# Low parts of six transposed tiles by a TensorE product and a ScalarE copy, in a graph network block

**Trace summary.** The page is one execution under the profiler, slowest core; times in us unless marked ns, Lnnn a source line. Parts: engine busy times, 40 slices in busy tenths (PEclk is TensorE's granted clock), DMA queues, the critical chain, the costliest instruction groups (busy, mean ns, idle before and its releaser), DMA issues.

```text
span 129.2 us, 3368 instructions
## 1 busy us (share of the span) xinstructions
PE 109.4 (85%) x1375; PEld 89.3 (69%) x1375; DVE 103.1 (80%) x199; ACT 59.2 (46%) x208; POOL 7.0 (5%) x27
## 2 busy tenths in 40 slices
PE   0269993999979988999999999999999999998300
PEld 0257773788857867888798887988879888576200
DVE  0999989957999999979999999999991488012590
ACT  5599378479430894258064460553605533200000
POOL 7208300000000000000000000000000000000000
PEclk9999998699999999999999999999999999999965
DMA  4999329995000007100000000000000000000097
GB/s 92 386 395 347 102 69 328 366 395 197 0 0 0 5 0 256 74 0 5 0 5 0 0 5 0 3 8 0 5 0 0 8 0 5 0 5 5 0 372 278
DMA packets 6219, 11.99 MB, mean 93 GB/s; under 512 B 421, under 2 KB 805, under 8 KB 6202
## 3 DMA queue, kind: packets, MB, share of 16 engines
q1 hardware_dynamic: 6010, 11.17, 24.0%
q0 software_dynamic: 192, 0.59, 1.5%
HBM read 9.66 MB, written 2.10 MB: 91 GB/s over the span
## 4 chain that ended last, share of the span: by engine, by line
PE 66%; DVE 23%; issue 3%; ACT 2%; DMA 2%; DVEq 1%
PE ps_a L886 13%; PE ps_g L903 12%; PE ps_g L905 12%; PE ps_g L904 12%; PE ps_g L836 9%; DVE oh_lo L405 4%; DVE words L450 4%; DVE xn L629 3%; PE ps_m L1016 2%; DVE h0t_lo L337 2%; DVE sup_lo L342 2%; DMA dst_flat<-in_dst_dram 2%; PE ps_m L830 1%; DVE below L310 1%; ACT h0t_hi L653 1%
## 5 line engine op out<-in xcount | busy, mean ns | idle before, releaser
L405 DVE TENSOR_TENSOR oh_lo<-iota,pairs 128x3072 f16<-128x3072 f16 x16 | 28.0, 1751 | 2.2 <-ACT pairs L671 1.0
L903 PE MATMUL ps_g<-sup_hi,at_hi 128*128 128x512 f32 x64 | 25.9, 404 | 0.0
L905 PE MATMUL ps_g<-sup_hi,at_lo 128*128 128x512 f32 x64 | 25.3, 396 | 0.0
L904 PE MATMUL ps_g<-sup_lo,at_hi 128*128 128x512 f32 x64 | 25.3, 395 | 0.0
L886 PEld LDWEIGHTS ps_a<-words,oh_lo 128*128 128x128 f16 x768 | 20.5, 96 | 3.5 <-issue 3.5
L886 PE MATMUL ps_a<-words,oh_lo 128*128 128x48 f16 (+1 forms) x768 | 21.4, 184 | 0.8 <-DVE words L450 0.8
L681 ACT ACTIVATE at_hi<-ps_a 128x128 fp32r<-128x128 f32 x64 | 16.7, 293 | 8.3 <-PE ps_a L886 8.3
L700 ACT ACTIVATE h<-ps_g,w_unscale 128x512 f32<-128x512 f32 x8 | 5.5, 688 | 24.4 <-PE ps_g L905 24.4
L450 DVE TENSOR_TENSOR words<-oh_se,w_de 128x1536 f16<-128x1536 f16 x16 | 15.2, 948 | 0.0
L681 ACT ACTIVATION_READ_ACCUMULATOR at_hi<-ps_a 128x1 f32 x64 | 14.4, 224 | 0.0
L905 PEld LDWEIGHTS ps_g<-sup_hi,at_lo 128*128 128x128 f32 x64 | 12.0, 188 | 2.9
(11 more groups left out here) (147 smaller groups left out, 135.0 us busy)
## 6 DMA issues: line engine op xcount, KB each, us to landing
w_gW<-in_L_gnn_gW_dram SPq DMA_DIRECT2D x3, 1024.0 KB, 5.3
xn<-in_x_dram SPq DMA_DIRECT2D x4, 512.0 KB, 6.8
out_dram<-xn SPq DMA_DIRECT2D x8, 256.0 KB, 2.4
w_W<-in_L_gnn_W_dram SPq DMA_DIRECT2D x2, 512.0 KB, 5.1
w_W<-in_L_gnn_W_dram SPq DMA_DIRECT2D x1, 1024.0 KB
w_W<-in_L_gnn_gWs_dram SPq DMA_DIRECT2D x1, 1024.0 KB, 13.1
b_sb<-in_L_gnn_b_dram SPq DMA_DIRECT2D x1, 256.0 KB, 8.2
dst_flat<-in_dst_dram SPq DMA_DIRECT2D x1, 132.0 KB, 2.2
```

What stands on the lines that cost most here:

```text
L405: v.tensor_tensor(oh_lo[:, b].rearrange("p c (k two) -> p c k two", two=2), in_pairs(iota_16[:, :]).broadcast_to([P, HC, P // 2, 2]), cols ...
L903: mm(o, at_hi[:, par, s, :], sup_hi[:, s, :], start=False, stop=False, skip_group_check=True)
L904: mm(o, at_hi[:, par, s, :], sup_lo[:, s, :], start=False, stop=False, skip_group_check=True)
L905: last = mm(o, at_lo[:, par, s, :], sup_hi[:, s, :], start=False, stop=s == MT - 1, skip_group_check=True)
```

**Starting point.**

- time, median of 3 runs: 130.95 us (129.99 to 131.89)
- the profiled execution's own time: 131.1 us
- its span: 129.2 us
- busy in the span: PE 109.4 us (85%), DVE 103.1 us (80%), ACT 59.2 us (46%)
- 19.2 to 21.9 us: PE busy 0.58 us, DVE 2.53, ACT 2.56; granted clock 0.91
- 21.9 to 25.2 us: PE busy 3.30 us, DVE 3.16, ACT 1.78; granted clock 0.56
- 25.2 to 29.8 us: PE busy 4.60 us, DVE 2.34, ACT 3.10; granted clock 1.00
- 29.8 to 40.0 us: PE busy 9.52 us, DVE 10.17, ACT 5.11; granted clock 1.00
- 40.0 to 50.0 us: PE busy 9.19 us, DVE 10.00, ACT 5.70; granted clock 1.00

**Reference program.**

```python
def gcn(h, W, b, act):
    support = h @ W                                   # 1024x512 @ 512x512
    msg = adj_vals[:, None] * support[src]            # 33792 edges
    agg = jax.ops.segment_sum(msg, dst, num_segments=N)
    return act(agg + b)
h = jnp.maximum(_layernorm(x, axis=-1), 0.0)
h = gcn(h, W0, b0, jax.nn.relu)
h = gcn(h, W1, b1, lambda x: x)
...
g = jax.nn.sigmoid(pooled)[graph_ids]
z = jax.nn.relu(g @ gW1 + gb1)
z = jax.nn.relu(z @ gW2 + gb2)
z = jax.nn.relu(z @ gW3 + gb3)
return x + z + (g @ gWs + gbs)
```

**Modification.** For tiles 2 to 7 the low part of the transposed tile is made in another way. TensorE adds the product of minus the identity (neg_r) and h0t_hi onto the bank that still holds the transpose (take_h0t), and ScalarE copies the bank out as h0t_lo (h0t_rest). VectorE's subtraction stays for tiles 0 and 1 only. The transposes are written as matmuls with is_transpose, so that the bank stays open for the added product. On TensorE the product for tile 2 comes behind the transposes of the edge sources, that for tile 3 behind the product of the range check, and each of the others ahead of the support tile of its number or, for tile 7, ahead of build 0. The waits follow: a new semaphore s_h0tk counts these products and s_h0tlo_act the copies.

```diff
@@ VectorE
             def h0t_low(m):
                 dve.wait_ge(s_h0thi, m + 1)
-                if m >= 2:
-                    dve.wait_ge(s_supp, m - 1)
                 v.tensor_tensor(h0t_lo[:, m % 2, :], ps_m[:, m % 2, :], h0t_hi[:, m % 2, :].bitcast(F32),
                                 ALU.subtract).then_inc(s_h0tlo, 1)
...
             sup_low(0)
-            h0t_low(2)
             weight_scale()
             edge_sources()
             sup_low(1)
-            h0t_low(3)
             edge_destinations()
             edge_weights()
...
             inverse_root(1)
-            h0t_low(4)
             sup_low(2)
...
                 sup_low(3)
-                h0t_low(5)
                 onehot_lo(1, 1, False)
                 factors(0)
                 sup_low(4)
-                h0t_low(6)
                 weighted(0, 0)
-                h0t_low(7)
                 sup_low(5)
@@ ScalarE
+            def h0t_rest(m):
+                act.wait_ge(s_h0tk, m - 1)
+                a.activation(h0t_lo[:, m % 2, :], ps_m[:, m % 2, :], ACT.Copy).then_inc(s_h0tlo_act, 1)
...
             h0t_out(2)
             sup_high(0)
+            h0t_rest(2)
             normalise(4)
             squares(6, 2, 7)
             sup_high(1)
             h0t_out(3)
             normalise(5)
             edge_values(0)
+            h0t_rest(3)
             edge_values(1)
             root(1)
             h0t_out(4)
             sup_high(2)
+            h0t_rest(4)
             edge_values(2)
             edge_values(3)
             normalise(6)
             sup_high(3)
             h0t_out(5)
             edge_values(4)
+            h0t_rest(5)
             normalise(7)
             sup_high(4)
             h0t_out(6)
+            h0t_rest(6)
             sup_high(5)
             h0t_out(7)
+            h0t_rest(7)
             sup_high(6)
@@ TensorE
             def transpose_h0(m):
                 pe.wait_ge(s_h0, m + 1)
-                if m >= 2:
+                if 2 <= m < 4:
                     pe.wait_ge(s_h0tlo, m - 1)
+                elif m >= 4:
+                    pe.wait_ge(s_h0tlo_act, m - 3)
                 for f in range(FT):
-                    last = nc.tensor.transpose(ps_m[:, m % 2, f * P:(f + 1) * P], h0[:, m % 2, f * P:(f + 1) * P],
-                                               ident[:, :])
+                    last = mm(ps_m[:, m % 2, f * P:(f + 1) * P], h0[:, m % 2, f * P:(f + 1) * P], ident[:, :],
+                              start=f == 0, stop=f == FT - 1, is_transpose=True, skip_group_check=True)
                 last.then_inc(s_h0tp, 1)
...
+            def take_h0t(m):
+                pe.wait_ge(s_neg, 1)
+                pe.wait_ge(s_h0thi, m + 1)
+                mm(ps_m[:, m % 2, :], neg_r[:, :], h0t_hi[:, m % 2, :], start=False, stop=True,
+                   skip_group_check=True).then_inc(s_h0tk, 1)
+
             def support_low(m):
-                pe.wait_ge(s_h0tlo, m + 1)
+                if m < 2:
+                    pe.wait_ge(s_h0tlo, m + 1)
+                else:
+                    pe.wait_ge(s_h0tlo_act, m - 1)
                 products(m, h0t_lo, w0_hi)
...
             transpose_h0(3)
             transpose_edges(S_LO)
             transpose_edges(S_HI)
+            take_h0t(2)
             support(2)
             transpose_h0(4)
             for r in (D_LO, W_HI, W_LO):
                 transpose_edges(r)
             pe.wait_ge(s_range, 1)
             mm(ps_a[:, 1, 1, 0:1], ones_16[:, :], in_range[:, :], start=True, stop=True).then_inc(s_okcnt, 1)
+            take_h0t(3)
             support(3)
             transpose_h0(5)
+            take_h0t(4)
             support(4)
             transpose_h0(6)
+            take_h0t(5)
             support(5)
             transpose_h0(7)
+            take_h0t(6)
             support_high(6)
             support_low(6)
+            take_h0t(7)
             pe.wait_ge(s_flag, 1)
```

More of the change, by code:

```diff
@@ L200, in gnn_block @@
             "s_onehot", "s_wk", "s_built", "s_taken", "s_atlo", "s_atlo_act", "s_c"))
-        s_sums, s_var, s_std, s_rstd, s_mean, s_h0, s_h0tp, s_h0thi, s_h0tlo = (sem(k) for k in (
-            "s_sums", "s_var", "s_std", "s_rstd", "s_mean", "s_h0", "s_h0tp", "s_h0thi", "s_h0tlo"))
+        s_sums, s_var, s_std, s_rstd, s_mean, s_h0, s_h0tp, s_h0thi, s_h0tk, s_h0tlo = (sem(k) for k in (
+            "s_sums", "s_var", "s_std", "s_rstd", "s_mean", "s_h0", "s_h0tp", "s_h0thi", "s_h0tk", "s_h0tlo"))
+        s_h0tlo_act = sem("s_h0tlo_act")
         s_w0hi, s_w0lo, s_supp, s_suphi, s_suplo = (sem(k) for k in (
@@ L578, in _ @@
                 for m in range(3, MT):
-                    if m + 2 < MT:
-                        h0t_low(m + 2)
                     sup_low(m)
```

**After the run.** Change in run time: +3.7%.

The changed kernel took 136.58 us (median of 4 runs, 134.70 to 136.93) against 131.20 us for the kernel before (129.99 to 131.89): a ratio of 1.037, 95% interval 1.0255 to 1.0485, so it is slower. The ratio compares the means of the fast executions: it leaves out the changed kernel's slow one of 136.93 us and takes in a fifth, of 135.79 us, that the median does not hold. The profiled execution took 134.7 us with a span of 132.9 us, 3.7 us more than before, and it is the fastest of the five.

A forecast was written before the change was run, and what follows sets the result against it. VectorE was taken to set the pace to about 49 us, TensorE from 50 to 112. The sum was 130.95 + 3.9 (early waits) - 2 (vanished subtractions) + 1.6 (later copies and build 0) = 134.5 us, 8 in 10 between 132.2 and 136.8.

The forecast's parts named there:

- Bound by VectorE before 50 us, by TensorE behind: VectorE sets the pace from about 19 to 49 us; TensorE is busy 61.93 of 62.00 us from 50 to 112.
- Tile 2: Product behind the edge transposes ends near 21.8 us; ScalarE waits, support tile 1's high part at 24.4, VectorE 3 us longer.
- Tile 3: Product behind the range product, about 28 us; ScalarE waits again, support tile 2's high part at about 31.1, 3.9 us late.
- Tiles 4 to 7: Later subtractions vanish, returning about 2 us; copies before edge values or high parts and build 0's wait cost back 1 to 2.
- Three vanished subtractions: On VectorE, the three subtractions that vanish later return about 2 us.
- copies and the product ahead of build 0: Copies before edge values or high parts, and build 0 awaiting the last product, cost 1 to 2 us, summed as 1.6.
- The gain that was hoped for: Five subtractions off VectorE's busy stretch before 50 us, worth roughly 3 us.
- the other way that the forecast named: Copies hold up nothing VectorE or TensorE needs, five subtractions come off: about 128.0 us; chance of over 2% faster 0.07.

**Why the prediction was right.**

The forecast was 134.5 us, slower by 3.55 us, with a range of 132.2 to 136.8; the measured time is 136.58 us, slower by a ratio of 1.037.

**The main cause.** ScalarE, which works in order, was made to wait for two products that TensorE reaches late, 3.70 us and then 2.21 us, with work behind the copies that VectorE needs at once. Moving only the two copies back in ScalarE's order, with every product left in place, brought the kernel from 136.58 to 132.19 us (ratio 1.0065 instead of 1.037). Moving only the two products forward brought 132.17 us. Keeping the new way for these two tiles alone, with the other four back on VectorE, kept the whole loss: 136.09 us, ratio 1.0378. Moving the first product alone gave 132.59 us (ratio 1.0156), with the second wait still 2.21 us long but over 2.5 us earlier: the waits chain.

On the order of the queues, the Trainium skill, "PSUM — Partial Sum Buffer", section "Engine vs sequencer instructions", says that the queues of ScalarE and VectorE are strictly first in, first out, and that matmuls start and end in program order. The traces here agree: the normalisation of tile 4, ready to run at about 17.9 us, when VectorE had its mean, started at 21.88, right behind the waiting copy.

**Bound by VectorE before 50 us, by TensorE behind.** Right for the kernel before. In the changed one VectorE sets the pace only to about 40.8 us, and from there to 49.6 TensorE does. The first aggregate product slipped by 3.53 us (50.13 to 53.66) and the span grew by 3.7; TensorE is busy for 61.93 of 62.00 us behind it in both traces.

**Tile 2.** The product was to end near 21.8 us; it ended at 21.34 (20.87 + 0.47). The high part of support tile 1 was expected at 24.4 us and came at 23.90. VectorE was to wait 3 us longer for it; its low part started at 24.61 instead of 21.45, 3.2 us later. (By its own 24.4 us and 0.68 us for the high part the forecast should have said 3.6.)

**Tile 3.** The range product was expected at 28 us and came at 27.98; the high part of support tile 2 at 31.1, and it came at 31.16. The loss of 3.9 us to this point was 3.97. The places after the change were forecast well; that the difference agrees to 0.1 us is in part luck. The trace before had a stretch of lowered clock from 21.9 to 25.2 us (0.56), which held back the transposes of tile 4 and with them ScalarE:

```profile
26.70 0.60 ACT L653 ACTIVATE h0t_hi<-ps_m 128x512 fp32r<-128x512 f32 x1 [2.21 <-PE ps_m L830]
```

The changed kernel's trace had no such stretch. In a run with tiles 2 and 3 back on VectorE, with the same work up to there and the clock at 1.00, the high part of support tile 2 started at 26.36 us instead of 27.19. Against that the delay is 4.8 us (31.16 less 26.36; the traces' starts differ by up to 0.4).

**Tiles 4 to 7.** Here two terms of the sum were too large, and they cancelled. Three vanished subtractions were to return 2 us, and copies and the product ahead of build 0 were to cost 1.6. On the path one of them returned 0.6 us: the low part of support tile 4 started at 40.02 us instead of 36.65, 3.37 late. From there the work goes over TensorE, through support tile 6 and the product for tile 7, and build 0 started at 43.07 us instead of 39.48, 3.59 late: 0.2 lost. The other two subtractions only made VectorE arrive early. Its second pair of weighted operands was 2.17 us late (42.54 instead of 40.37), and it then stood 0.69 us for build 0. The first aggregate product was 3.53 us late, where the forecast had 3.5. That close match is luck; each of the two terms missed by over 1 us.

**The size.** The ratio makes the loss 4.9 us (131.2 times 0.037), with 3.3 to 6.4 us by the interval, and the medians differ by 5.4. The forecast of 3.55 and the 3.7 of the two traces lie in the lower part of that. The forecast took its loss from a trace and added it to a median, and said nothing of the clock. The profiled execution of the changed kernel was its fastest, 134.7 us at a mean granted clock of 0.974; two others took 136.7 and 136.9 us at 0.960. For these the clock is a likely part. Two more took 136.5 us at 0.972 and 135.8 at 0.971, and what they lose is open: the only trace of this kernel is the fastest execution's.

**The gain that was hoped for.** The relief of VectorE is real, 3.1 us less busy, but it never showed as time: the other way that the forecast named, copies that hold up nothing and 128.0 us, was not reached by any placement. With the copies or the products of tiles 2 and 3 moved the kernel is 0.65 to 0.8% slower than before, and with tile 4's copy moved too it is 0.56% slower (131.36 us). The last one has its first aggregate product at 49.75 us, 0.4 ahead of the trace before, and is still not faster in the median. That trace of before had the stretch of slow clock, which this one had not, so the two starts are not like for like. The same holds for the times: every execution of these three kernels had a mean clock of 0.972 or more, and most of those of the kernel before had 0.965 to 0.971. Against the latter's executions at 0.977 to 0.980 alone (medians 130.3 and 130.2 us on the two chips of these runs) the three are slower by 1.9, 1.9 and 1.2 us. How that divides is not settled: waits of ScalarE for these products are left in all three (with tile 4's copy moved too, 1.95 us for tile 3's product, and 2.54 us of VectorE's behind it), and the extra products and copies are the rival. The Trainium skill, "Perfetto Trace Analysis", section "Optimizing Scalar/DVE Operations", says that if VectorE is saturated, moving some work to ScalarE may make sense. Here, with ScalarE busy for under half of the span, no placement that was tried made it pay.

**What to carry to other kernels.**

When work is moved to an engine with room, look at the instruction that it will stand in front of, not at the engine's busy share. A copy that waits for another engine takes its whole wait out of the in-order queue, and the price is paid where that queue's next results are needed. Put the producer as early as its data allow and the waiting copy as late as its consumer allows: here either move alone removed most of the loss (from 136.58 to 132.2 us, against 131.20 before). Work taken off an engine returns time only where that engine is still what the next step waits for: two of the vanished subtractions only let VectorE arrive early at a wait.

**What the runs showed of the hardware.**

In the profiled execution before, TensorE idled 2.18 us ahead of the edge transposes, and the granted clock of 21.9 to 25.2 us was then 0.56 (1.00 is the upper level, 2.4 GHz, and 0.56 a stretch mostly at the lower, 1.2 GHz). In the changed kernel's the idle time there was 1.69 us, and the clock stayed at 1.00. The four products that follow took 2.06 us before, and 1.07 after (TensorE's timeline of the kernel before, then of the one after):

```profile
21.88 2.06 PE L836 MATMUL ps_g<-w_hi,h0t_hi 128*128 128x512 f32 x4
```

```profile
21.18 1.07 PE L839 MATMUL ps_g<-w_hi,h0t_hi 128*128 128x512 f32 x4
```

So part of the delay was masked in this pair of traces. It also hides work: TensorE's busy time rose by only 0.8 us, though the six added products take 2.8 us, since the support products took 27.7 us after and 29.8 before.

The kernel before shows both cases: with a mean clock of 0.977 to 0.980 its executions took 129.7 to 130.7 us, with 0.965 to 0.970 130.6 to 132.2 us (17 executions on one chip).

The length of the idle time does not tell which case comes. With tiles 2 and 3 back on VectorE TensorE idled 2.29 us ahead of the edge transposes, longer than the 2.18 before, and the clock stayed at 1.00. With tiles 4 to 7 back on VectorE it idled 1.16, 0.31 and 0.91 us up to the range product, the changed kernel's 1.15, 0.31 and 0.91 almost exactly, yet the clock was 0.92 in 25.2 to 29.8 us and 0.87 in 29.8 to 40.0, where the changed kernel had 1.00. The support products behind it:

```profile
29.05 1.86 PE L848 MATMUL ps_g<-w_hi,h0t_hi 128*128 128x512 f32 x4
...
30.71 1.91 PE L848 MATMUL ps_g<-w_hi,h0t_lo 128*128 128x512 f32 x4
```

The changed kernel's took 1.08 and 1.13 us. The clock was in favour of the changed kernel in this pair, so it is not what made the changed one slower there.
